# Stacking DMAs write runs of adjacent rows instead of every fourth row

## The chip, the cores and the metric

One core of a Trainium2 chip runs the program. The metric is the device time of one execution in microseconds (us). The engines are PE (matrix products), DVE (vector), ACT (scalar functions), POOL (general purpose) and SP, which here only issues DMA transfers; the transfers themselves run on 16 DMA engines. Each engine works through its own list of instructions, and semaphores order them across engines.

## The reference

The input `x` has 128 batches of 64 tokens with 128 features, `ctx_1024` has the same shape. Two layers follow one another:

```python
x = x + xattn(layernorm(x), ctx, ctx)      # 16 heads of 8 features
x = x + ffn(layernorm(x))

# xattn
q, k, v = Q @ Wq.T + bq, K @ Wk.T + bk, V @ Wv.T + bv       # split into 16 heads
scores  = einsum('bhqd,bhkd->bhqk', q, k) / sqrt(8)
out     = (softmax(scores) @ v) joined @ Wo.T + bo

# ffn, on all tokens together
score = softmax(gelu(batchnorm(conv(x))) @ lin.T + lin_b)    # one for outputs, one for inputs
out   = (x @ weight) * top32(score_out) + (x * top32(score_in)) @ weight + bias
```

## The kernel before

**Groups and stages.** The 128 batches are worked in 16 groups of 8 batches, held as four pairs. The first stage does the attention of all groups and collects the batch-norm statistics; the second stage, which needs these statistics, does the gated product of all groups, with the top 32 taken by rounds of eight on VectorE. The change lies in the first stage.

**Scores from bf16 parts.** A query or key in float32 is split into three bf16 parts (`q_parts` by DVE, `k_parts` by POOL, `PARTS = 3`), and the scores come from one matrix product over a stack of rows: three query parts against the last of the key order, two against the next, one against the last (`RUNS = (3, 2, 1)`). With eight features a head that makes `ROWS = 48` rows for one batch of a pair (`a` = 0) and 48 for the other (`a` = 1), so `MROWS = 96` rows of the 128 partitions. The query stack `qst` has all 96 rows full; the key stack `kst` holds the keys of batch `a` in that batch's rows only, and zeros elsewhere, written once at the start. Four more rows, 96 to 99, hold minus ones in `kst` (loaded once, L244) and the row maxima in `qst` (written by ACT's queue, L570). There are three stacks of each kind (`STACKS = 3`), used in turn.

**How the stacks are filled.** SP writes the parts to a scratch tensor in HBM (`write_parts`, L253, two DMAs for the keys and two for the queries), and reads them back in the stacks' order (`stack`, L265): for each `a` three DMAs of 24, 16 and 8 rows (192, 128 and 64 KB), six for the keys and six for the queries. A row has 8 KB. The helper `spread` (L44 to L47) gives the rows that a DMA fills: every fourth row, with a start that depends on the run and on `a`. The same rows are used for queries and keys, so the product over the rows is a sum in another order of rows.

**The order on SP** in step `t` of the first stage: the twelve stacking DMAs of group t+1 (after the row maxima of group t-1 have gone through ACT, `act_mT`, and the key side of group t-2 is done, `pe_col`), then the loads of `x` for group t+5 and of the context for t+3, then the scratch writes of group t+2. All of them are in one queue. The stack of a group waits for that group's scratch writes (`k_out`, `q_out`).

**The order on PE** in step `t` mixes two groups: the row scores of group t (`query_side`, L356, eight blocks, from which DVE takes row maxima at L721), and the transposed scores, exponentials and values of group t-1 (`key_side` L306, `values` L321), with the projections of later groups between them (`keys` L376, `queries` L382). Block 0 of `query_side` waits for all twelve stacking DMAs of its group (L349 and L350); `keys` waits for the context load.

Of the kernel before, what the change touches and what calls it, by code (L numbers as in the profile page):

```python
# [14 lines left out]
DH = DIM // HEADS  # L15
# [7 lines left out]

RUNS = (3, 2, 1)
ROWS = sum(RUNS) * DH
STRIDE = 4
MROWS = 2 * ROWS
KROWS = MROWS + 4
VW = DH + 1
# [9 lines left out]
STACK = 16 * 2 * len(RUNS)  # L39
WRITES = 16 * 2  # L40
RESTS = 10


def spread(a, n):  # L44

    start = {3: 0, 2: 1, 1: 1 + STRIDE * 2 * DH}[n] + 2 * a
    return slice(start, start + STRIDE * (n * DH - 1) + 1, STRIDE)  # L47


def wait(eng, sem, value):  # L50

    if value > 0:
        eng.wait_ge(sem, value)


def build(nc, x, ctxT, wq, wk, wv, wo, bqk, bv, bo, bf, ffn_w, conv, gate_cols, lin_w, ident, minus_rows, ones_row, out):
    with ExitStack() as ctx:
        def sb(name, shape, dt=F32):
            return ctx.enter_context(nc.sbuf_tensor(name, shape, dt))
# [12 lines left out]
        qst = [sb(f"qst{s}", [128, HEADS, HALF], BF16) for s in range(STACKS)]  # L72
        kst = [sb(f"kst{s}", [128, HEADS, 2, SEQ * PAIRS], BF16) for s in range(STACKS)]
# [120 lines left out]
        def there(g):  # L194
            return 0 <= g < GROUPS

        def tile(tensor, g):
            return tensor[:, PAIRS * g:PAIRS * (g + 1), :]
# [4 lines left out]
        def slot(g):  # L203
            return g % STACKS

        def uses(g):

            return g // STACKS + 1
# [4 lines left out]
        @block.sync  # L213
        def _(sp):
            def load_x(g):
                if g >= 4:

                    wait(sp, dve_ag1, g - 3)
                sp.dma_start(tile(xr, g), tile(x, g)).then_inc(x_in[g % 4], 16)

            def load_ctx(g):
                wait(sp, pe_v, g - CTX_RING + 1)
                sp.dma_start(cT[g % CTX_RING][:, :, :], ctxT[:, g]).then_inc(ctx_in[g % CTX_RING], 16)

            load_x(0)
            load_ctx(0)
            for dst, src in ((wk_sb, wk), (bqk_sb, bqk), (wq_sb, wq)):
                sp.dma_start(dst[:, :], src).then_inc(qk_in, 16)
            sp.dma_start(idf[:, :], ident).then_inc(id_in, 16)
            load_x(1)  # L230
            load_ctx(1)
            for dst, src in ((wv_sb, wv), (wo_sb, wo), (bv_wide, bv), (bo_row, bo), (conv_sb, conv), (gcol, gate_cols),
                             (wf_sb, ffn_w), (lin_sb, lin_w), (bf_row, bf)):
                sp.dma_start(dst[:, :], src).then_inc(rest_in, 16)
            sp.dma_start(gates[2 * GATES:2 * GATES + 1, :], ones_row).then_inc(rest_in, 16)
            for s in range(STACKS):

                if s == 1:
                    sp.wait_ge(gp_zero, 1)
                else:  # L240
                    sp.wait_ge(dve_zero, s // 2 + 1)
                if s == 2:
                    load_x(2)
                sp.dma_start(kst[s][MROWS:KROWS, :, :, :].rearrange("r h a t -> r (h a t)"), minus_rows).then_inc(rows_in, 16)  # L244

            def write_parts(g, parts, scratch, done, moved, ready):
                s = g % 2
                wait(sp, ready, 4 * g + 4)
                if g >= 2:

                    wait(sp, moved[slot(g - 2)], STACK * uses(g - 2))
                for a in range(2):
                    sp.dma_start(scratch[s][a].rearrange("n c t -> c n t"),  # L253
                                 parts[:, :, a * HALF:(a + 1) * HALF]).then_inc(done[s], 16)

            def stack(g, scratch, done, moved, to_keys):
                s, d = g % 2, slot(g)
                wait(sp, done[s], WRITES * (g // 2 + 1))
                for a in range(2):
                    for n in RUNS:  # L260
                        first = PARTS - n if to_keys else 0
                        src = scratch[s][a, first:first + n].rearrange("n (i h) t -> (n i) h t", h=HEADS)
                        rows = spread(a, n)
                        dst = kst[d][rows, :, a, :] if to_keys else qst[d][rows, :, :]
                        sp.dma_start(dst, src).then_inc(moved[d], 16)  # L265

            for t in range(FIRST, LAST + 1):
                if there(t + 1):

                    wait(sp, act_mT, 2 * t)  # L270
                    wait(sp, pe_col, 8 * (t - 1))
                    stack(t + 1, k_scratch, k_out, k_moved, True)
                    stack(t + 1, q_scratch, q_out, q_moved, False)
                if 3 <= t + 5 < GROUPS:
                    load_x(t + 5)
                if 2 <= t + 3 < GROUPS:
                    load_ctx(t + 3)
                if there(t + 2):
                    write_parts(t + 2, k_parts, k_scratch, k_out, k_moved, gp_split)
                    write_parts(t + 2, q_parts, q_scratch, q_out, q_moved, dve_split)  # L280

            for g in range(GROUPS):
                wait(sp, g2_sum, 4 * g + 4)
                sp.dma_start(tile(out, g), y_sb[g % 2][:, :, :]).then_inc(out_done[g % 2], 16)
            for s in range(2):
                sp.wait_ge(out_done[s], 16 * GROUPS // 2)
# [710 lines left out]
```

## Time and profile before

Three runs gave 620.35, 621.24 and 622.44 us; the median is 621.24 us.

| what | value |
|---|---|
| profiled execution | 620.35 us |
| its span | 618.6 us |
| PE busy | 461.1 us (75%) |
| DVE busy | 464.1 us (75%) |
| ACT busy | 388.5 us (63%) |
| POOL busy | 281.2 us (45%) |
| hardware queue of SP | 51.27 MB, 29.2% of 16 engines |

The span is the time from the first to the last instruction of one execution; the time beside it also holds what lies around the program. Busy shares are means over the span. The page's slices cut the span in 40 equal parts, each digit the busy share in tenths. A DMA share is the part of the 16 DMA engines that packets kept busy. The chain of waits follows the work that ended last backwards, at each step to what released it.

### The profile page before, as it was taken

To read this page: it belongs to the slowest core of one execution; us is meant where nothing else is said; L and a number is where in the kernel's file an instruction comes from. 1 tells how busy PE (TensorE), PEld (TensorE's weight loads), DVE (VectorE), ACT (ScalarE), POOL (GpSimd) and SP (SyncE) were. 2 spreads that over 40 slices of the span, in tenths; PEclk is the share of its full clock that TensorE was granted. 3 is DMA by queue.
4 is the path that set the end of the run, shared out by engine and by line. 5 is a ranking of instruction groups with operands and counts; after the bars stand their busy time and mean duration, and the time that the engine had idled before them with its cause. 6 is when DMAs were issued, how large, how long until landed. Compare 5 with 4: busy or idle time off the path is not lost.

```text
span 618.6 us, 15602 instructions
## 1 busy us (share of the span) xinstructions
PE 461.1 (75%) x5186; PEld 352.2 (57%) x5186; DVE 464.1 (75%) x2221; ACT 388.5 (63%) x1060; POOL 281.2 (45%) x346
## 2 busy tenths in 40 slices
PE   3368999999999999999998546676666666666432
PEld 1135777767777677776787434455454555555331
DVE  7454776677666777666755219999999999999990
ACT  3324667666676667676546478777766666677762
POOL 6354145543255433454110110666666666556655
PEclk9985899999899999899998755555555555555555
DMA  5666366544575455644420000000000000000000
GB/s 142 166 193 187 104 179 186 134 138 147 161 191 141 132 154 150 173 142 127 110 63 5 1 1 1 18 18 17 19 17 18 19 17 17 17 19 18 17 30 23
DMA packets 64953, 52.80 MB, mean 85 GB/s; under 512 B 6810, under 2 KB 57179, under 8 KB 63323
## 3 DMA queue, kind: packets, MB, share of 16 engines
q1 hardware_dynamic: 62696, 51.27, 29.2%
q8 instruction: 42, 0.69, 0.5%
q10 hardware_dynamic: 2176, 0.52, 0.4%
q14 instruction: 39, 0.32, 0.2%
HBM read 34.47 MB, written 16.78 MB: 83 GB/s over the span
## 4 chain that ended last, share of the span: by engine, by line
DVE 48%; PE 38%; issue 6%; POOL 2%; ACT 2%; DMA 2%; SPq 2%; POOLq 0%; ACTq 0%; DVEq 0%
DVE kst L845 20%; DVE top_next L836 11%; PE ps_pv L321 11%; PE ps_row L356 7%; DVE m L721 5%; DVE top_first L836 4%; PE ps_col L306 4%; PE ps_proj L376 3%; PE ps_proj L389 3%; PE ps_proj L382 2%; PE ps_turn L397 2%; PE ps_mix L342 2%; PE ps_proj L404 1%; SPq L265 1%; PE ps_mix L367 1%
## 5 line engine op out<-in xcount | busy, mean ns | idle before, releaser
L721 DVE TENSOR_REDUCE m<-ps_row 128x8 f32<-128x512 f32 x128 | 86.4, 686 | 46.8 <-PE ps_row L356 46.8
L845 DVE MATCH_REPLACE8 kst<-top_next,kst 128x128 f32<-128x128 f32 x384 | 113.0, 531 | 0.0
L845 DVE MATCH_VALUE_LOAD kst<-top_next,kst 128x8 f32 x384 | 92.8, 335 | 0.0
L356 PE MATMUL ps_row<-kst,qst 96*64 96x128 bf16 x1024 | 89.0, 292 | 3.3 <-DMA qst<-q_scratch 1.7
L836 DVE MAX8 top_next<-kst 128x8 f32<-128x128 f32 x384 | 89.9, 527 | 0.0
L858 POOL TENSOR_SCALAR ve<-ag 128x4 f32<-128x4 f32 x32 | 7.6, 237 | 180.7 <-DVE ag L713 179.4
L529 ACT ACTIVATE pT<-ps_col 128x512 f32<-128x512 f32 x128 | 69.8, 599 | 20.2 <-PE ps_col L306 19.7
L321 PEld LDWEIGHTS ps_pv<-vx,pT 128*64 128x64 f32 x2048 | 66.7, 140 | 16.1 <-issue 10.6
L321 PE MATMUL ps_pv<-vx,pT 128*64 128x18 f32 x2048 | 72.6, 214 | 0.5 <-ACT pT L529 0.5
L356 PEld LDWEIGHTS ps_row<-kst,qst 96*64 96x64 bf16 x1024 | 53.7, 122 | 28.2 <-issue 23.5
L503 PE MATMUL ps_proj<-wf_sb,x2T 128*128 128x128 f32 x128 | 33.2, 441 | 45.8 <-ACT x2T L665 45.8
L503 PEld LDWEIGHTS ps_proj<-wf_sb,x2T 128*128 128x128 f32 x128 | 28.5, 327 | 52.3 <-ACT x2T L665 52.3
L534 ACT ACTIVATE x2n<-xr,nm,rs 128x128 f32<-128x128 f32 x128 | 52.4, 489 | 8.2 <-POOL nm L865 8.2
L306 PEld LDWEIGHTS ps_col<-qst,kst 100*128 100x128 bf16 x1024 | 45.0, 119 | 3.9 <-issue 3.3
L306 PE MATMUL ps_col<-qst,kst 100*128 100x64 bf16 x1024 | 47.2, 202 | 0.0
L659 ACT ACTIVATE kst<-kst,neg_max 128x128 f32<-128x128 f32 x128 | 39.1, 392 | 6.6 <-DVE kst L845 6.6
L513 PE MATMUL ps_pv<-idf,kst 128*128 128x128 f32 x64 | 17.9, 435 | 33.0 <-POOL kst L930 33.0
L518 PE MATMUL ps_mix<-wf_sb,q 128*128 128x128 f32 x128 | 33.2, 441 | 11.0 <-ACT q L684 11.0
L922 POOL TENSOR_SCALAR neg_max<-top_first 128x4 f32<-128x4 f32 x32 | 7.1, 222 | 74.9 <-DVE top_first L836 74.9
L926 POOL TENSOR_TENSOR kst<-kst 128x1024 f32<-128x1024 f32 x16 | 37.6, 2353 | 6.8 <-ACT kst L659 6.8
L688 ACT ACTIVATE k<-ps_mix,rsum 128x128 f32<-128x128 f32 x64 | 18.2, 367 | 34.6 <-PE ps_mix L518 34.6
L518 PEld LDWEIGHTS ps_mix<-wf_sb,q 128*128 128x128 f32 x128 | 28.5, 327 | 17.4 <-ACT q L684 17.4
(99 smaller groups left out, 1116.0 us busy)
## 6 DMA issues: line engine op xcount, KB each, us to landing
k_scratch<-k_parts SPq DMA_DIRECT2D x32, 192.0 KB, 3.7
q_scratch<-q_parts SPq DMA_DIRECT2D x32, 192.0 KB, 2.8
kst<-k_scratch SPq DMA_DIRECT2D x32, 192.0 KB
qst<-q_scratch SPq DMA_DIRECT2D x32, 192.0 KB
xr<-in_x_dram SPq DMA_DIRECT2D x16, 256.0 KB, 4.2
cT<-in_ctxT_dram SPq DMA_DIRECT2D x16, 256.0 KB, 4.4
kst<-k_scratch SPq DMA_DIRECT2D x32, 128.0 KB
qst<-q_scratch SPq DMA_DIRECT2D x32, 128.0 KB
```

The source lines that it names most:

```text
L306: mm = pe.matmul(ps_col[pp][:, hh, :], k_cols(s, KROWS, h, p), qst[s][0:KROWS, h, p * SEQ:(p + 1) * SEQ], start=True, stop=True)
L321: mm = pe.matmul(pv_flat[pp * SEQ:(pp + 1) * SEQ, h * 2 * VW:(h + 1) * 2 * VW], pT[:, 2 * j + pp, hh, :], vx[s][:, 2 * hp + pp, h, :], sta ...
L356: mm = pe.matmul(ps_row[b % 2][pp * SEQ:(pp + 1) * SEQ, hh, :, :], qst[s][0:MROWS, h, p * SEQ:(p + 1) * SEQ], k_cols(s, MROWS, h, p), star ...
L503: mm = pe.matmul(ps_proj[:, p * DIM:(p + 1) * DIM], x2T[:, p * 128:(p + 1) * 128], wf_sb[:, :], start=True, stop=True)
L518: mm = pe.matmul(ps_mix[:, p * DIM:(p + 1) * DIM], xsT[:, p * 128:(p + 1) * 128], wf_sb[:, :], start=True, stop=True)
L529: act.activation(pT[:, b % PT_RING, :, :], ps_col[b % 2][:, :, :], ACT.Exp, scale=SCALE).then_inc(act_exp, 1)
L534: ins = act.activation(dst[:, p, :], xr[:, PAIRS * g + p, :], ACT.Identity, bias=nm[:, n:n + 1], scale=rs[:, n:n + 1])
L659: ins = act.activation(part, part, ACT.Exp, bias=neg_max[s][:, n:n + 1])
L721: dve.tensor_reduce(m32[:, b // 4, :, 4 * j:4 * j + 4].rearrange("q a h -> q h a"), ps_row[b % 2][:, :, :, :], AX.X, ALU.max).then_inc(dve ...
L836: ins = dve.max(top[:, n, :], src)
L845: ins = dve.match_replace(picked[s][:, p, cols], top[:, n, :], src, PICKED)
L926: pool.tensor_tensor(expd[s][:, :, :], expd[s][:, :, :], picked[s][:, :, :], ALU.subtract).then_inc(g2_gate, 1)
```

## The change

The rows of the stacks are given out one run behind the other: batch `a` of a pair starts at row `48 * a`, and its three DMAs fill 24, 16 and 8 rows without gaps. The helper `spread` and its constant are removed.

```diff
-STRIDE = 4
...
-def spread(a, n):
-
-    start = {3: 0, 2: 1, 1: 1 + STRIDE * 2 * DH}[n] + 2 * a
-    return slice(start, start + STRIDE * (n * DH - 1) + 1, STRIDE)
...
                 for a in range(2):
+                    r = a * ROWS
                     for n in RUNS:
                         first = PARTS - n if to_keys else 0
                         src = scratch[s][a, first:first + n].rearrange("n (i h) t -> (n i) h t", h=HEADS)
-                        rows = spread(a, n)
-                        dst = kst[d][rows, :, a, :] if to_keys else qst[d][rows, :, :]
+                        dst = kst[d][r:r + n * DH, :, a, :] if to_keys else qst[d][r:r + n * DH, :, :]
                         sp.dma_start(dst, src).then_inc(moved[d], 16)
+                        r += n * DH
```

## Rows read from the trace of the kernel before

**Rows 1.** The page, span in 40 equal slices, busy tenths of the DMA engines.
```profile
DMA  5666366544575455644420000000000000000000
```
**Rows 2.** Busy time by stretch: both halves; stretch, length, engines (instructions), clock, DMA share, GB/s.
```profile
0.00:352.00 352.00, 304.52 (x4668) 229.59 (x4668) 227.27 (x662) 210.12 (x427) 133.16 (x209) 0.94 0.50 137
352.00:618.60 266.60, 156.56 (x518) 122.65 (x518) 236.84 (x1560) 178.38 (x633) 148.09 (x137) 0.50 0.05 17
```
**Rows 3.** Timeline of PE, 128 to 152 us: start, length, line, operation, tiles, count.
```profile
128.02 0.63 PE L356 MATMUL ps_row<-kst,qst 96*64 96x128 bf16 x8
...
146.94 0.63 PE L356 MATMUL ps_row<-kst,qst 96*64 96x128 bf16 x8
```
**Rows 4.** Timeline of SP's DMA issues, 100 to 160 us.
```profile
131.11 4.95 SPq L265 DMA_DIRECT2D kst<-k_scratch  x6
136.10 3.94 SPq L265 DMA_DIRECT2D qst<-q_scratch  x6
140.08 0.44 SPq L219 DMA_DIRECT2D xr<-in_x_dram  x1
```
**Rows 5.** Line 265: issue time in ns (min/median/max), and who waited for it (us, times).
```profile
L265 SPq DMA_DIRECT2D kst<-k_scratch x96: 554/691/1277, 21.9 to 307.6; - x96
L265 SPq DMA_DIRECT2D qst<-q_scratch x96: 523/617/996, 26.3 to 311.7; - x96
...
  PE ps_row L356: 1.7, 1
```
**Rows 6.** Chain of waits in order of time, 0 to 60 us: start, length, what.
```profile
14.80 7.10 DMA k_scratch<-k_parts
...
29.68 0.61 SPq L265
```
**Rows 7.** Timeline of PE, 30 to 54 us, with idle time before and its releaser.
```profile
33.34 0.66 PE L356 MATMUL ps_row<-kst,qst 96*64 96x128 bf16 x8 [1.65 <-DMA qst<-q_scratch]
35.23 2.08 PE L376 MATMUL ps_proj<-cT,wk_sb 128*128 128x512 f32 x2 [1.24 <-DMA cT<-in_ctxT_dram]
...
49.64 0.66 PE L356 MATMUL ps_row<-kst,qst 96*64 96x128 bf16 x8
```
**Rows 8.** The page of all DMA issues: tiles, queue, count, size of each.
```profile
kst<-in_minus_rows_dram SPq DMA_DIRECT2D x3, 64.0 KB
```
**Rows 9.** Busy time by stretch, as rows 2, around the loads of rows 8.
```profile
9.90:14.00 4.10, 1.98 (x5) 1.21 (x6) 3.91 (x2) 1.89 (x5) 3.72 (x5) 1.00 0.26 40
9.90:11.20 1.30, 0.00 (x0) 0.00 (x0) 1.30 (x1) 1.29 (x4) 1.22 (x2) 1.00 0.34 77
11.20:14.00 2.80, 1.98 (x5) 1.21 (x6) 2.61 (x2) 0.60 (x1) 2.50 (x4) 1.00 0.22 23
```
**Rows 10.** Busy time by stretch: a stack being moved, and the fullest microsecond.
```profile
133.00:140.00 7.00, 6.34 (x116) 4.78 (x114) 4.30 (x16) 4.70 (x12) 6.21 (x12) 1.00 0.66 183
124.00:125.00 1.00, 1.00 (x28) 0.72 (x26) 0.97 (x3) 1.00 (x4) 0.00 (x0) 1.00 1.11 346
```
**Rows 11.** Timeline of SP's DMA issues, 18 to 76 us.
```profile
40.65 4.29 SPq L265 DMA_DIRECT2D qst<-q_scratch  x6
...
56.54 4.37 SPq L265 DMA_DIRECT2D qst<-q_scratch  x6
```
**Rows 12.** Timeline of PE, 68 to 76 us.
```profile
71.61 0.63 PE L356 MATMUL ps_row<-kst,qst 96*64 96x128 bf16 x8
```
**Rows 13.** What SP waited for, 90 to 310 us: total us, times, longest.
```profile
SPq L265 <- ACT mT L566: 48.3, 12, 5.1
...
SPq L53 <- DMA k_scratch<-k_parts: 9.8, 8, 2.2
```
**Rows 14.** Busy time by stretch of 10 us, as rows 2.
```profile
30.00:40.00 10.00, 6.69 (x40) 3.67 (x42) 2.76 (x10) 2.01 (x4) 2.61 (x3) 1.00 0.71 206
40.00:50.00 10.00, 6.18 (x61) 4.72 (x55) 8.57 (x15) 3.97 (x9) 5.79 (x8) 0.61 0.72 215
...
90.00:100.00 10.00, 8.96 (x143) 6.07 (x141) 7.19 (x28) 6.46 (x13) 5.40 (x9) 1.00 0.35 93
```

## The prediction

> **What bounds the kernel now.** I read the page first, then the two halves of the span, then the stretch around one stacking step. The page shows a span cut in two: the DMA line is busy in the first 21 of 40 slices and empty after them [rows 1]. The halves in one view: up to 352 us PE is busy 304.5 of 352 us and the DMA engines half the time; behind it DVE is busy 236.8 of 266.6 us and the DMA share is 0.05 [rows 2]. The changed lines run only in the first half, which PE ends: a transfer costs there only what it makes PE wait. Inside it, one group's scores begin on PE at 128.02 and the next group's at 146.94, a period of 18.9 us [rows 3]. The twelve stacking DMAs that the later one needs are issued from 131.11 to 140.04 on SP, the loads right behind them [rows 4]. In the whole trace PE waited on such a DMA once, for 1.7 us [rows 5]: in the steady state the stack is hidden. That once is group 0, where PE starts at 33.34, 3.05 us after the last of its twelve issues ended at 30.29 [rows 6, 7]. With the same 3.05 us the steady stack lands at 143.1, and 3.85 us are left before PE asks for it. That cover is the number on which the forecast turns.
>
> **What the change does to the DMAs.** Number, bytes, order, semaphores and piece sizes stay: six DMAs of 192, 128 and 64 KB for the keys, six for the queries, 768 KB each, 8 KB to a row. Both operands are permuted alike and the contraction still runs over the same 96 rows, so PE's instructions and their durations stay; taken at nothing, with no cover needed. The two loads and four scratch writes issued behind the stack are the same, but they sit on the same queue and come later if the stack does. What changes is which rows one DMA fills: now every fourth row, afterwards 24, 16 or 8 adjacent ones. So of any four adjacent rows one DMA fills one row (8 KB) now, and all four (32 KB) afterwards.
>
> **The price of adjacent rows.** The nearest rows are the loads of the minus-one rows: 64 KB into four adjacent rows, 96 to 99, of each key stack. They are three of 64 KB [rows 8]; from 9.9 to 14.0 us two of them and one single-row load of 32 KB are nearly alone on the queue. It moved 40 GB/s in that stretch while 0.26 of the engines, some four of sixteen, were busy; its first 1.3 us moved 77 GB/s, the rest 23 GB/s at a share of 0.22 [rows 9]: four engines write fast for a moment and then hold each other up. With the loads over all 128 rows and a scratch write the same queue moved 346 GB/s in one microsecond [rows 10]. So four adjacent rows take in 23 to 40 GB/s, and 32 KB of them last 0.82 to 1.42 us. I take 29 GB/s, 1.13 us, nearer to the slow end because the fast moment is spent once and a stack is a long train. As every one of the twelve DMAs has 32 KB for each block of four rows that it touches, whether it has six, four or two blocks, each then lasts 1.13 us.
>
> Today the twelve go out in 8.4 us (21.9 to 30.29 [rows 6]), 0.70 us each, and the landing follows the issue. If they follow one another at 1.13 us, the last one is late by 11 x 0.43 = 4.7 us; at 40 GB/s by 11 x 0.12 = 1.3 us; at 23 GB/s by 11 x 0.72 = 7.9 us. That they follow one another, not side by side on different rows, is the choice here. For it: the engines are already busy at a share of 0.66 while a stack of today moves [rows 10]; the free third is no room for two at once.
>
> The Trainium skill, page "SBUF — State Buffer", section "Door 1: The DMA port swizzle", says that four neighbouring partitions lie behind one of sixteen DMA ports and gives 27.6 GB/s for partitions 0 to 3; the trace's 23 to 40 agrees. As an estimate by that page the pace would be 1.19 us, the delay 5.4 us and the time some 650 us. The section "Can I just issue two DMAs to hit both halves?" of the same page says that two DMAs on different partitions serialise (6% gained); no row here shows such a pair alone, and by that rule the twelve do queue up.
>
> **Start-up.** The chain runs through this place: the scratch write lands at 21.90 (14.80 + 7.10), SP issues group 0's stack until 30.29 [rows 6], and PE's key projection at 35.23 waits for the context load that is issued behind the stack [rows 7]. Group 0's scores and that load both come 4.7 us later, so PE is 4.7 us late from there. The scratch write of group 1 queues behind the same stack, so stack 1 is issued as much later. It now ends its issue at 44.94 [rows 11], lands by the 3.05 us at 47.99, and PE asks at 49.64 [rows 7]: cover 1.65 us. Its own delay of 4.7 less 1.65 gives 3.1 us more. Stack 2 ends its issue at 60.91 [rows 11] and PE asks at 71.61 [rows 12]: cover 7.65 us, no more cost. Start-up: 4.7 + 3.1 = 7.8 us (1.3 and 14.2 at the two ends).
>
> **Steady state.** Groups 3 to 15 are 13 groups, each taken to have the cover of 3.85 us read off one of them. 4.7 - 3.85 leaves 0.9 us that PE waits in each; the wait then repeats, as SP issues the next stack only after the row maxima of the step before have passed ACT (48.3 us of waiting in 12 groups [rows 13]), and these hang on PE's scores. 13 x 0.9 = 11.7 us (0 and 13 x 4.05 = 52.6 at the two ends). Behind the stack and the loads stands the key scratch write for the next stack; SP waited on that landing 8 times already, 9.8 us in all [rows 13], so it comes late in the same groups by about the same, beside and not on top of the PE wait.
>
> PE's granted clock is 1.00 (2.4 GHz) in 90 to 100 us with PE busy 8.96 of 10, and 0.61, mostly the lower level of 1.2 GHz, in 40 to 50 us, behind a stretch where PE was busy 6.69 of 10 [rows 14]. A wait of 0.9 in 18.9 us leaves PE busier than that, so I count nothing for the clock. If the start-up's wait draws out the slow stretch, its price is one iteration of 22.0 us (49.64 to 71.61 [rows 7, 12]) for 18.9, 3 us, inside the range.
>
> **Sum.** 620.35 (span 618.6 and 1.75 around it) + 7.8 + 11.7 = 639.85. The profiled run stands 0.9 below the median of 621.24, so 641. With the two prices at their ends: 620.35 + 1.3 + 0.9 = 622.6, and 620.35 + 66.8 + 0.9 = 688.
>
> **Rivals.**
> 1. *Hidden.* The DMAs on different blocks of rows overlap, or the fast first moment covers most of a block; the stack then keeps the issue pace within a microsecond or so. For it: 77 GB/s in the first 1.3 us [rows 9], and 3.85 us of cover in the steady state. Against it: group 0 has no cover. Time 620.35 + 0 to 1.3 + 0.9 = 621 to 622.6.
> 2. *The queue becomes the bound.* If the engines that share one DMA take its rows so that only half of its blocks fill at a time, the 24-row DMA lasts 2 x 1.13 and a stack 16 x 1.13 = 18.1 us instead of 8.4. The delay is 9.7 us, of which 5.85 are left after the cover, in 13 groups: 76 us, with 9.7 + 8.05 + 2.05 of start-up in groups 0 to 2: 717 us. For it: 0.22 of share with 23 GB/s shows that engines do block one another [rows 9]. Against: 346 GB/s over all rows [rows 10], and no row shows such an order.
> 3. *Faster.* A plain run of rows is cheaper to issue. The stacking issues last 0.69 and 0.62 us in the median [rows 5], the 128-row load behind them 0.44 [rows 4]. If all twelve took 0.44 and the gap of 0.04, group 0's stack would go out in 5.8 us, and the chain at the start, which consists of these issues, is 2.6 us shorter: 618.6 us. It decides if adjacent rows cost the engines nothing. Against: the queries' DMAs move whole rows of 8 KB already and still need 0.62 us, so the issue time seems to come from something else than the step between rows.
>
> **Chances.** Forecast (adjacent rows hold the engines up, time 623.1 to 688): 0.64. Hidden: 0.15. Queue as bound: 0.15. Faster: 0.06. A measurement here tells about 0.3% from no change, 1.9 us. Slower by over that: 0.64 + 0.15 + 0.01 of the hidden case = 0.80; within: 0.14; faster: 0.06. The range reaches from the hidden case's 621 to the slow end of the price, 688, and leaves out the queue as bound and the faster case, 0.2 in all.
>
> **What would show it.** Right: PE's scores wait for the stacking DMA in most groups, 0.5 to 4 us each; group 0's scores start at about 38 and not at 33.3; PE's period is 19.5 to 20.5 us; the DMA share in the first half rises well above 0.50 while the GB/s fall; the second half stays at 266.6 us. SP's issue times should stay at 0.6 to 0.7 us. The landing after the last issue grows from 3.05 to about 7.8 us. Wrong: PE never waits on a DMA after group 1, or the DMA share stays at 0.50 (then adjacent rows cost nothing), or the period goes beyond 23 us with the queue never empty (rival 2), or the stacking issues themselves get longer or shorter.

## The result and the profile after

Four executions of the changed kernel gave 644.3 to 651.0 us, median 646.9 us, beside 621.8 us for the kernel before in the same job. The ratio is 1.0412, 95% interval 1.0346 to 1.0481: 4.1% slower, about 25 us. The profiled execution took 643.67 us (span 641.9), 23.3 us over the profiled one of before. Ratios leave out executions that ran disturbed (half of those of e7, its profiled one among them, and half of those of e8), so a ratio can differ from the quotient of two medians.

The page of the changed kernel: busy tenths of the DMA engines in 40 slices, the hardware queue (packets, MB, share), the chain that ended last by engine and by line, and median landing times of issues (count, KB, us).

```profile
DMA  5877867698767987777761000000000000000000
...
q1 hardware_dynamic: 62696, 51.27, 41.3%
...
DVE 39%; PE 27%; DMA 15%; SPq 7%; issue 6%; ACT 4%; POOL 2%; POOLq 0%; ACTq 0%; DVEq 0%
...
k_scratch<-k_parts SPq DMA_DIRECT2D x32, 192.0 KB, 9.6
q_scratch<-q_parts SPq DMA_DIRECT2D x32, 192.0 KB, 5.8
...
xr<-in_x_dram SPq DMA_DIRECT2D x16, 256.0 KB, 9.6
cT<-in_ctxT_dram SPq DMA_DIRECT2D x16, 256.0 KB, 9.9
```

The queue carries the same 62,696 packets and 51.27 MB as before, but keeps the engines busy for 41.3% of the span, not 29.2%. None of the first 21 slices is under five tenths now; in [rows 1] eight of them are. DMA work now makes 15% of the chain, and what else stands on the queue lands later: loads of x 9.6 us after issue instead of 4.2, key scratch writes 9.6 instead of 3.7.

The halves, answering [rows 2]: stretch, length, busy time of PE, PEld, DVE, ACT and POOL (instructions), granted clock, DMA share, GB/s.

```profile
0.00:375.30 375.30, 311.00 (x4668) 232.75 (x4668) 228.46 (x662) 209.96 (x427) 133.42 (x209) 0.92 0.69 129
375.30:641.90 266.60, 155.48 (x518) 121.75 (x518) 236.87 (x1560) 178.64 (x633) 148.24 (x137) 0.51 0.04 17
```

All 23.3 us lie in the first half: 352 became 375.3, and the second half is 266.6 as before. PE is busy 6.5 us longer, at a granted clock of 0.92 for 0.94, and idle 16.8 us longer (64.3 for 47.5).

To see where, the first half is cut at the first score product of group 0, of group 2 and of group 15. The kernel before:

```profile
0.00:33.34 33.34, 11.65 (x24) 4.75 (x24) 18.86 (x44) 11.36 (x20) 17.65 (x26) 1.00 0.63 157
33.34:71.61 38.27, 32.41 (x363) 23.01 (x364) 21.45 (x53) 15.41 (x30) 13.60 (x19) 0.69 0.60 174
71.61:318.20 246.59, 232.04 (x3787) 177.91 (x3788) 169.95 (x513) 165.18 (x341) 98.51 (x157) 0.98 0.53 147
318.20:352.00 33.80, 28.43 (x499) 23.92 (x499) 17.01 (x54) 18.17 (x38) 3.39 (x8) 0.90 0.02 4
```

The changed kernel, cut at the same instructions:

```profile
0.00:39.17 39.17, 11.64 (x23) 4.74 (x24) 18.93 (x44) 11.35 (x20) 17.62 (x26) 1.00 0.71 146
39.17:81.11 41.94, 33.20 (x363) 23.00 (x364) 21.03 (x53) 15.52 (x30) 13.55 (x18) 0.67 0.81 146
81.11:342.80 261.69, 238.68 (x3784) 182.23 (x3784) 172.13 (x516) 165.61 (x341) 98.84 (x157) 0.95 0.76 139
342.80:375.30 32.50, 27.48 (x499) 22.78 (x499) 16.36 (x52) 17.49 (x37) 3.40 (x8) 0.95 0.02 4
```

| stretch | longer by | PE busy more | PE idle more | forecast |
|---|---|---|---|---|
| to the scores of group 0 | 5.8 | 0.0 | 5.8 | 4.7 |
| group 0 to group 2 | 3.7 | 0.8 | 2.9 | 3.1 |
| group 2 to group 15 (13 periods) | 15.1 | 6.6 | 8.5 | 11.7 |
| group 15 to the end of the half | -1.3 | -0.9 | -0.4 | 0 |

PE's first score products, answering [rows 3] and [rows 7]; in brackets the idle time before and its releaser.

```profile
39.17 0.66 PE L350 MATMUL ps_row<-kst,qst 96*64 96x128 bf16 x8 [7.62 <-DMA qst<-q_scratch]
...
58.20 0.65 PE L350 MATMUL ps_row<-kst,qst 96*64 96x128 bf16 x8 [3.67 <-DMA qst<-q_scratch]
...
141.39 0.63 PE L350 MATMUL ps_row<-kst,qst 96*64 96x128 bf16 x8 [0.55 <-DMA qst<-q_scratch]
...
161.13 0.63 PE L350 MATMUL ps_row<-kst,qst 96*64 96x128 bf16 x8 [1.08 <-DMA qst<-q_scratch]
```

The issues on SP, answering [rows 4] (and, first, the queries' six of group 0), and between the two steady stacks the copy of the row maxima on ACT that the second one waits for.

```profile
26.31 2.33 SPq L258 DMA_DIRECT2D qst<-q_scratch  x6
...
124.98 4.44 SPq L258 DMA_DIRECT2D kst<-k_scratch  x6
129.47 3.00 SPq L258 DMA_DIRECT2D qst<-q_scratch  x6
...
144.52 4.43 SPq L258 DMA_DIRECT2D kst<-k_scratch  x6
149.00 3.33 SPq L258 DMA_DIRECT2D qst<-q_scratch  x6
```

```profile
144.23 0.26 ACT L560 ACTIVATE mT<-ps_mix 64x128 bf16<-64x128 bf16 x1
```

These rows hold the loop that sets the pace in the steps in which PE waits for the stack. PE's scores start at 141.39; ACT copies the row maxima at 144.23 to 144.49; SP starts the next stack at 144.52, 3.1 us behind PE's scores, as before (128.02 to 131.11 [rows 3, 4]). The stack lets PE go at 161.13, 16.6 us after its first issue, and the turn begins again: 3.1 + 16.6 = 19.7 us. Over the six later groups for which PE waited, the stack took 16.1 to 16.9 us, 16.5 on average. Before, it took about 12.0 us (131.11 to the 143.1 of the prediction), and PE's own work, 18.9 us a group, was longer than 3.1 + 12.0 = 15.1.

Issue times and waiters, answering [rows 5] (ns, min/median/max; us and times), and two rows of all that SP waited for (whole span).

```profile
L258 SPq DMA_DIRECT2D kst<-k_scratch x96: 583/670/1333, 21.8 to 330.5; - x96
L258 SPq DMA_DIRECT2D qst<-q_scratch x96: 271/339/2054, 26.3 to 333.2; - x96
...
  PE ps_row L350: 16.8, 8
```

```profile
SPq L46 <- DMA k_scratch<-k_parts: 59.9, 13, 5.8
...
SPq L258 <- ACT mT L560: 20.0, 12, 3.8
```

PE waited for the stack 8 times, 16.8 us, for once and 1.7 us before: 7.6 us in group 0, 3.7 in group 1, 5.5 in six of the later groups.

### The profile page after: what moved, and what is told of

It reads as the page before. It is cut to its first block, busy times and chain, and to the rows that moved or that the text cites. A ratio compares the mean times of both kernels' runs of the same rounds, so it can differ in the third digit from the quotient of the medians.

```text
span 641.9 us, 15602 instructions
## 1 busy us (share of the span) xinstructions
PE 466.5 (73%) x5186; PEld 354.5 (55%) x5186; DVE 465.3 (72%) x2221; ACT 388.6 (61%) x1060; POOL 281.7 (44%) x346
## 3 DMA queue, kind: packets, MB, share of 16 engines
q1 hardware_dynamic: 62696, 51.27, 41.3%
## 4 chain that ended last, share of the span: by engine, by line
DVE 39%; PE 27%; DMA 15%; SPq 7%; issue 6%; ACT 4%; POOL 2%; POOLq 0%; ACTq 0%; DVEq 0%
DVE kst L839 19%; DVE top_next L830 11%; DMA qst<-q_scratch 9%; SPq L258 7%; PE ps_pv L315 6%; PE ps_row L350 5%; DVE top_first L830 4%; PE ps_col L300 3%; DMA qst<-mT 3%; PE ps_mix L336 2%; PE ps_proj L370 2%; PE ps_proj L376 2%; DMA cT<-in_ctxT_dram 2%; PE ps_proj L383 2%; DVE m L715 1%
## 5 line engine op out<-in xcount | busy, mean ns | idle before, releaser
L839 DVE MATCH_REPLACE8 kst<-top_next,kst 128x128 f32<-128x128 f32 x384 | 108.6, 437 | 0.0
L350 PE MATMUL ps_row<-kst,qst 96*64 96x128 bf16 x1024 | 89.0, 292 | 23.8 <-DMA qst<-q_scratch 16.8
L830 DVE MAX8 top_next<-kst 128x8 f32<-128x128 f32 x384 | 85.6, 435 | 0.0
L839 DVE MATCH_VALUE_LOAD kst<-top_next,kst 128x8 f32 x384 | 83.2, 242 | 0.0
L315 PEld LDWEIGHTS ps_pv<-vx,pT 128*64 128x64 f32 x2048 | 67.4, 142 | 16.5 <-issue 10.6
L507 PE MATMUL ps_pv<-idf,kst 128*128 128x128 f32 x64 | 17.8, 434 | 33.0 <-POOL kst L924 33.0
L682 ACT ACTIVATE k<-ps_mix,rsum 128x128 f32<-128x128 f32 x64 | 18.3, 368 | 34.6 <-PE ps_mix L512 34.6
```

Of the source, the lines that this page charges most:

```text
L315: mm = pe.matmul(pv_flat[pp * SEQ:(pp + 1) * SEQ, h * 2 * VW:(h + 1) * 2 * VW], pT[:, 2 * j + pp, hh, :], vx[s][:, 2 * hp + pp, h, :], sta ...
L350: mm = pe.matmul(ps_row[b % 2][pp * SEQ:(pp + 1) * SEQ, hh, :, :], qst[s][0:MROWS, h, p * SEQ:(p + 1) * SEQ], k_cols(s, MROWS, h, p), star ...
L830: ins = dve.max(top[:, n, :], src)
L839: ins = dve.match_replace(picked[s][:, p, cols], top[:, n, :], src, PICKED)
```

## The experiments

In the expectations, A is the theory of the prediction: the DMA engines that share four adjacent rows hold each other up, the stack lands some 4 to 5 us later, and what exceeds the cover is lost. "Spread" means every fourth row, "adjacent" a run of rows. The kernel before had medians of 620.72 us beside e1 to e4, 620.14 beside e5 to e8 and 619.57 beside e9.

**e1: every second row, each batch in its own half of the rows as in the change**

```diff
+STRIDE = 2
+    start = {3: 0, 2: 1, 1: 1 + STRIDE * 2 * DH}[n] + ROWS * a
```

> Every second row instead of every fourth or every one: a DMA fills two of any four adjacent rows, 16 KB. Theory A (four adjacent rows take in only some 26 GB/s of one DMA's data, and a delay costs only what exceeds the cover): 0.6 us per DMA, under the issue pace of 0.70, so no steady cost; 621 to 626 us, start-up at most +3. Theory B (the loss comes from the flat, gapless form of the destination, which also makes the query issues shorter, 0.34 instead of 0.62 us): as before, 621 to 623 us, with query issues at 0.62 us. Theory C (the loss grows evenly with how tightly rows are packed, with no cover in between): half of the loss, 632 to 636 us.

Measured 618.19 us, ratio 0.9966 (0.9925 to 1.0007): no loss, and no gain that can be told from none. The queue's share is 32.6%, and PE waits for the stack once, in group 0, for 2.8 us. Group 0's scores begin at 34.38, 1.0 us later than before and not 5.8. So neither the place of the two batches nor the missing stride of four costs the time; adjacency does, and a distance of two removes nearly all of it.

**e2 and e7: adjacent rows in groups 0 to 2 only, and in groups 3 to 15 only**

```diff
-                        rows = spread(a, n)
+                        rows = run(a, n) if g < STACKS else spread(a, n)
```

That is e2; e7 has `spread` and `run` the other way round.

> Adjacent rows for groups 0 to 2 alone, spread rows for groups 3 to 15; the stacks keep rows of earlier groups, so the scores of groups 3 to 15 hold wrong terms, and only the time is read. Theory A: the start-up's share alone, group 2's scores late by some 9.5 us as in the changed kernel, and no PE wait on stacking DMAs afterwards: 630 to 633 us. If the steady state carried all of the loss: 621 to 624 us. If a late start also cost a longer stretch of slow PE clock: above 634 us.

> Spread rows for groups 0 to 2, adjacent rows for groups 3 to 15; the stacks keep rows of earlier groups, so the scores of groups 3 to 15 hold wrong terms, and only the time is read. Theory A (start-up and steady state pay one after the other): the rest of the loss, 25 less the 10 us that adjacent rows in groups 0 to 2 alone cost: 634 to 638 us, group 2's scores start at about 71.6 us as before. If the steady loss needed the late start: 621 to 628 us.

e2: 630.71 us, ratio 1.0172 (1.0112 to 1.0231), some 10.7 us. PE in e2 waits in groups 0, 1 and 2 and never after:

```profile
39.44 0.65 PE L362 MATMUL ps_row<-kst,qst 96*64 96x128 bf16 x8 [7.00 <-DMA qst<-q_scratch]
...
59.05 0.65 PE L362 MATMUL ps_row<-kst,qst 96*64 96x128 bf16 x8 [4.80 <-DMA qst<-q_scratch]
...
79.12 0.63 PE L362 MATMUL ps_row<-kst,qst 96*64 96x128 bf16 x8 [1.11 <-DMA qst<-q_scratch]
```

The time is in the range expected; group 2's scores begin 7.5 us late (79.12 for 71.61), not 9.5. e7: ratio 1.0213 (1.0117 to 1.0309), some 13.2 us, just under the range expected and within its own interval of it. The two parts add up to 3.9%, for 4.1% measured on the whole: as far as these intervals tell (7 to 14 and 7 to 19 us), start-up and steady state are two losses that stand beside each other, of the order forecast for each (7.8 and 11.7 us).

**e3 and e4: adjacent rows for the queries alone, and for the keys alone** (keys and queries then lie differently, so the products pair wrong terms)

```diff
-                        rows = spread(a, n)
+                        rows = spread(a, n) if to_keys else run(a, n)
```

That is e3; e4 has the two the other way round.

> Adjacent rows for the query stack alone, spread rows for the keys; queries and keys then meet in the wrong rows, so the scores are wrong, and only the time is read. Theory A: six of twelve DMAs are slow, the landing comes some 3 us later than before, under the cover of 3.85 us in the steady state; start-up +3 to +5: 624 to 628 us, PE waits on a stacking DMA in groups 0 and 1 only. Theory B (the flat form of the queries' destination is the cause): nearly all of the loss, 640 to 647 us. Theory C (no cover): half, 632 to 636 us.

> Adjacent rows for the key stack alone, spread rows for the queries; wrong scores again, only the time is read. Theory A: the keys' data ends about 3 us later, the queries' six run behind it and catch up a little as they leave faster than they are issued: landing 2 to 4 us later, 622 to 627 us. Theory B: as before, 621 to 623 us. Theory C: half, 632 to 636 us. The key issues should stay at 0.69 us in all of them.

e3: 630.91 us, ratio 1.0163 (1.0100 to 1.0226), above what A gave. e4: 627.38 us, ratio 1.0081 (1.0034 to 1.0127), as A gave. In both PE waits for the stack in groups 0 and 1 alone, 6.5 and 6.4 us. Neither side carries the whole loss; together they cost 2.4% against 4.1% for both at once, as a cover would have it that swallows half a delay and not a whole one. But A explains only the start-up's waits of e3. Its trace also shows three long steps between 73 and 138 us (20.2, 21.2 and 23.3 us, at clocks of 0.92, 1.00 and 0.78) in which PE waits for no stack. A stretch of e3 across the last two, and the stop of PE that lies in it:

```profile
110.00:120.00 10.00, 7.76 (x61) 4.77 (x58) 5.11 (x17) 3.28 (x7) 1.40 (x3) 0.73 0.37 105
```

```profile
113.64 0.55 PE L417 MATMUL ps_turn<-idf,xn 128*128 128x128 f32 x3 [2.06 <-issue]
```

PE is busy 7.76 us of 10 at a clock of 0.73 while the DMA share is 0.37. It stood still for 2.06 us in the middle of four equal products, with no releaser in the trace; such stops come back below. Whether the stop brought the clock down stays open.

**e5 and e6: the loads of x and context issued ahead of the stack, with adjacent rows and with spread ones**

```diff
             for t in range(FIRST, LAST + 1):
+                if 3 <= t + 5 < GROUPS:
+                    load_x(t + 5)
+                if 2 <= t + 3 < GROUPS:
+                    load_ctx(t + 3)
                 if there(t + 1):
...
-                if 3 <= t + 5 < GROUPS:
-                    load_x(t + 5)
-                if 2 <= t + 3 < GROUPS:
-                    load_ctx(t + 3)
```

> The changed kernel with one more edit: the loads of x and of the context are issued ahead of the twelve stacking DMAs instead of behind them. Theory A1 (the steady loss is the landing of the stack itself: SP issues it some 3.1 us after PE's first scores, it lands 16 to 17 us later, and that sum is the period): the period stays at about 20 us; only the start-up gains, as the context load no longer waits behind the stack, 1 to 4 us: 643 to 646 us. Theory A2 (the period is set by what queues behind the stack, above all the key scratch write for which SP waited 60 us in all): each group gains up to 2 us, 620 to 632 us.

> The kernel before with the same edit alone: loads ahead of the stack. In the steady state both are hidden, nothing changes. At the start PE's key projection at 35.23 us no longer waits for the context load behind the stack, and the scratch write of group 1 goes out about 1 us earlier: 1 to 2 us faster, 619 to 620 us where the kernel before has 621; no change if the slow stretch of PE's clock takes it back.

e6: 619.36 us, ratio 1.0002 (0.9963 to 1.0042); with spread rows the order brings no gain that can be told from none (the 1 to 2 us expected lie inside the interval). e5: 635.33 us, ratio 1.0225 (1.0169 to 1.0280), between the two ranges expected, so both missed: with adjacent rows the order gives back nearly half of the loss. Two stretches of e5, the first from the scores of group 3 to those of group 9, and the same two of the changed kernel:

```profile
94.20:210.30 116.10, 109.47 (x1753) 83.81 (x1752) 80.57 (x247) 78.52 (x163) 48.59 (x78) 0.97 0.74 152
40.00:80.00 40.00, 32.44 (x414) 21.71 (x410) 24.48 (x66) 17.88 (x35) 14.55 (x20) 0.83 0.79 154
```

```profile
40.00:80.00 40.00, 31.47 (x349) 21.94 (x349) 19.78 (x50) 15.30 (x29) 13.55 (x18) 0.66 0.82 144
101.00:222.10 121.10, 112.17 (x1754) 84.95 (x1755) 80.28 (x243) 77.88 (x161) 48.82 (x78) 0.94 0.78 146
```

Six groups take 116.1 us for 121.1; 2.7 of these 5.0 us are PE busy less at a higher clock, 2.3 are less idle time. In e5 the loads land in 4.5 us, SP waits 27.1 us for key scratch writes, not 59.9, and PE waits for the stack 5 times, 12.3 us. From 40 to 80 us the clock is 0.83 for 0.66, and PE does 414 products for 349. How much of the gain is the landing and how much the clock, and whether one brings the other, isn't settled.

**e8: the same adjacent rows, but the DMAs of the two batches, which fill different halves of the rows, in turn**

```diff
-                for a in range(2):
-                    for n in RUNS:
+                for n in RUNS:
+                    for a in range(2):
```

> Adjacent rows, but the six DMAs of a stack alternate between the halves: rows 0 to 23, then 48 to 71, 24 to 39, 72 to 87, 40 to 47, 88 to 95. Theory A (the engines take the queue's DMAs in order, and each DMA is held up inside its own blocks of four rows): no change, 643 to 650 us, landing 16 to 17 us after the first issue. Rival (two neighbouring DMAs on distant rows can run side by side, and only the old order put them on rows that get in each other's way): landing 13 to 15 us, 627 to 638 us.

Ratio 1.0358 (1.0277 to 1.0439), whose interval overlaps that of the change (1.0346 to 1.0481); PE waits 9 times, 15.5 us, and the queue's share is 41.2%. In the eight of these steps behind group 0 the stack takes 16.0 to 17.0 us from its first issue to PE's scores, as A said. Neighbours in the queue that touch different rows don't overlap enough to show. The Trainium skill, page "SBUF — State Buffer", section "Can I just issue two DMAs to hit both halves?", says that two concurrent DMAs, one at partition 0 and one at partition 64, moved only 6% more than a single one; this run agrees for DMAs of 8 to 24 rows.

**e9: spread rows, and six more spread DMAs, of 7/8 length, into a spare tile ahead of the twelve**

```diff
+                if to_keys:
+                    wait(sp, spare_in, STACK * g)
+                    for a in range(2):
+                        for n in RUNS:
+                            src = scratch[s][a, PARTS - n:PARTS].rearrange("n (i h) t -> (n i) h t", h=HEADS)
+                            sp.dma_start(spare[spread(a, n), :, :], src[:, :, 0:7 * HALF // 8]).then_inc(spare_in, 16)
```

> The kernel before, spread rows, with six more DMAs ahead of each group's twelve: they read the same key parts into a spare tile, spread rows too, seven eighths of the length. No row is adjacent to another of its DMA; only the landing is put off, by the six issues' 4.4 us, to some 16 us after the first of the twelve would have been issued. Theory A (only the landing counts, whatever puts it off, and only beyond the cover of 3.85 us): start-up 4.4 + 2.75 us, steady state 13 x 0.55 us, together +14: 630 to 640 us, with PE waiting on stacking DMAs in many groups. Rival (adjacent rows also harm by something else, the row maxima's DMA or PE itself, and a late landing alone is mostly absorbed): 621 to 628 us.

642.36 us, 2 us above the range expected; ratio 1.0345 (1.0254 to 1.0437), some 21.4 us. PE waits for the stack 11 times, 21.2 us. SP's issues of one step of e9, and the PE products that wait for them and for group 0's:

```profile
101.08 4.61 SPq L266 DMA_DIRECT2D spare<-k_scratch  x6
105.73 4.18 SPq L273 DMA_DIRECT2D kst<-k_scratch  x6
109.96 4.25 SPq L273 DMA_DIRECT2D qst<-q_scratch  x6
```

```profile
38.41 0.66 PE L365 MATMUL ps_row<-kst,qst 96*64 96x128 bf16 x8 [6.61 <-DMA qst<-q_scratch]
...
117.56 0.63 PE L365 MATMUL ps_row<-kst,qst 96*64 96x128 bf16 x8 [0.66 <-DMA qst<-q_scratch]
```

101.08 to 117.56 is 16.5 us from first issue to PE, what the adjacent stack takes. The rows are spread, loads land in 4.2 us as before, and the queue's share is 34.6%. The kernel loses nearly as much as by the change. So a stack that lands this late is enough for a loss of this size without any adjacent rows. It is not the landing alone that e9 moves, though: the six DMAs also bring 11 MB more onto the queue (62.28 MB for 51.27) and hold SP 4.6 us in each step.

## Why the prediction was right, and where it was not

The time came inside the range (646.9 us for 641, 621 to 688), by the mechanism named, but three terms were off, and that the sum is so near is partly luck, as they were off both ways. On the profiled executions the forecast's 19.5 us became 23.3: start-up 1.7 more, steady idle time 3.2 less, steady busy time at a lower clock 6.6 more, the end of the half 1.3 less: 8.3 too small against 4.5 too large.

- *Price of adjacent rows: agrees.* No single DMA's time is seen; the price is worked out from landings, taking the twelve to follow one another. From the 12.0 us of before, eleven issue paces of 0.70 leave 4.3 us; with 16.5 us the pace becomes (16.5 - 4.3) / 11 = 1.11 us for 32 KB, 29.5 GB/s, for 1.13 us and 29 GB/s forecast. In group 0, 11.4 us from first issue to scores became 17.3 (21.84 to 39.17), and the same sum gives 1.24 us, 26.5 GB/s. The Trainium skill, page "SBUF — State Buffer", section "Door 1: The DMA port swizzle", gives 27.6 GB/s for partitions 0 to 3; the two stand on either side of it. e1 shows that adjacency is the cause, e8 agrees that the DMAs follow one another. Why four adjacent rows fill so slowly is seen in no trace.
- *Start-up: right in place, 1.7 us short.* Group 0's scores came at 39.17, 5.8 us later for 4.7, as the pace there was 1.24 us and not 1.13; group 1's wait of 3.67 us followed, and group 2 stood 9.5 us late for 7.8. e2 alone costs 10.7 us.
- *Steady state: right by the step, too large as a wait.* The six steps (first scores of one group to those of the next) at full clock take 19.66 us on average, ten such steps of before 18.86: 0.8 us more, as the loop says (3.1 + 16.5 = 19.6 us) and near the 0.9 forecast. But the term 13 x 0.9 = 11.7 us was to be waiting for stacks, and PE waited for them only 5.5 us, in six groups, not some in each of 13. It idled 8.5 us more in all. With the landing as measured (16.5 for 12.0 us, so 4.5 late and not 4.7) the prediction's own sum gives 13 x (4.5 - 3.85) = 8.4 us, but that the two agree is luck too: 5.8 us of the idle time are stops that the prediction did not have, and waits that were there before became 3.5 us shorter. In these stops PE stands still inside a batch of products, where the kernel waits for nothing, and the trace names no releaser ("issue"; us, times, longest; then one of them):

```profile
PE ps_row L350 <- issue: 4.8, 3, 2.8
...
PE ps_turn L405 <- issue: 1.0, 1, 1.0
...
181.23 0.40 PE L350 MATMUL ps_row<-kst,qst 96*64 96x128 bf16 x4 [1.30 <-issue]
```

  Between group 2 and the end of the scores such stops of 0.7 us and more stand in the changed kernel, e3, e4, e5 and e8 (8.7 us there), where later groups have adjacent rows, and not once in the kernel before, e1, e2, e6 and e9, where these have none. Each of the four here ends about 2.5 to 3.4 us after a 16 KB packet on the instruction queue q8 began, and that packet came some 11.5 to 14 us after the one ahead of it; before, these packets stand at most 10.5 us apart. So the loading of PE's instructions may have been held up as well, a second way in which adjacent rows cost time. No run tests it, and two such gaps (148 to 160 and 207 to 221 us) brought no stop.
- *The clock: missed.* "I count nothing for the clock" was wrong by 6.6 us in the steady state: PE was busy 238.68 us for 232.04, over practically as many products, at 0.95 for 0.98; seven of the 13 steps have a clock below 1.00, for three before. In one step both this and a stop show: from 161.13 the next scores should come at 180.8 by the loop (SP's issue at 164.28 + 16.5); they came at 182.9. PE was busy 19.7 us in this step, for 17.8 to 18.0 in those at full clock, and the stop of 1.30 us shown above lies in it. The clock fell on the way, 1.00 in the first of these stretches and 0.83 in the second:

```profile
160.00:170.00 10.00, 8.47 (x138) 5.76 (x137) 6.61 (x27) 5.96 (x13) 5.04 (x8) 1.00 0.53 136
170.00:180.00 10.00, 9.62 (x145) 8.27 (x145) 6.03 (x15) 7.07 (x16) 3.09 (x6) 0.83 0.99 146
```

  PE was busy 8.47 of 10 us ahead of the fall and 9.62 in it, so the lower level of 1.2 GHz stretched work there, not a wait. That the change is the cause of such falls was not shown: the kernel before has them too, in two steps of 20.25 us at a clock of 0.92 among others of 18.9.
- *Key scratch write beside the wait and not on top: right, but not "by about the same".* SP waits 59.9 us for these writes in 13 steps, for 11.3 us before, some 3.7 us more a step and not 0.9; still the row maxima end the waiting 12 times after it, 20.0 us in all. What the prediction left out is the reverse, what the later loads do to the stack and the step; e5 gives nearly half of the loss back.
- *Issue times stay at 0.6 to 0.7 us: wrong for the queries.* Their median fell from 617 to 339 ns; the keys' stayed (691 to 670). The prediction had named this as a sign of being wrong. It was rival 3's mechanism, and it came without its gain: in group 0 the twelve issues ended at 28.64 (26.31 + 2.33), 1.65 us earlier than before, and the scores began 5.8 us later. The landing after the last issue grew from 3.05 to 10.5 us, more than the 7.8 forecast: the issues ended 1.65 us earlier and the landing came 1.1 us later than forecast.
- *The rivals and the signs.* Hidden fell with the waits of 7.6 and 3.7 us; the cover hid most of the delay in the steady steps and none in group 0. PE waited for the stack in 8 of 16 groups, not in most. The queue as bound (717 us) fell with the mean period of 20.1 us, within the 19.5 to 20.5 forecast. The DMA share rose from 0.50 to 0.69 and the GB/s fell from 137 to 129, as the forecast said; the second half stayed.

## What to carry to other kernels

Where a DMA fills only 8 to 24 rows and something waits for it, leave gaps between its rows: adjacent rows cost 4.1% here, and every second row was as good as every fourth. Price a slower transfer at its last landing, follow it round the loop that issues the next one, and compare that loop with the period of the busiest engine; start-up has little cover or none and is counted apart. And give a term to the clock even if the engine gets only a little more idle.

## What the runs showed of the hardware beside this

- A DMA into one flat run of whole rows was issued in 0.34 us, the same bytes into every fourth row in 0.62; the keys' DMA, which skips within each row, stayed at 0.67.
- Engines that hold each other up count as busy. In this stretch of the changed kernel, with a stack and the loads behind it, the DMA share is 0.95 at 137 GB/s, where a spread stack had 0.66 at 183 [rows 10]:

```profile
146.00:157.00 11.00, 10.33 (x205) 8.45 (x203) 6.96 (x23) 8.75 (x20) 6.94 (x12) 1.00 0.95 137
```

- The wait reaches other queues. In the chain of the changed kernel stands a transfer of 16 KB of row maxima, issued by ACT, with 11.2 us to its landing, for which PE then waited 0.5 us (start, length, what):

```profile
48.10 11.22 DMA qst<-mT
```
